# Block attention on eight cores: parameters asked for first, the first half unit loaded and projected in two column pieces

### What does this kernel compute?

```python
y = jnp.einsum('oc,bchw->bohw', w_ptg, x) + b_ptg[None, :, None, None]
# pad y to a multiple of 16 with one more block; pixel_unshuffle by 8, then by 4:
# blocks of 16 tokens (4x4 patches), each token with 1024 features for each of q, k, g
qn = yb[:, :, :OUT_CH]
qt = yb[:, :, OUT_CH:2 * OUT_CH]
g = yb[:, :, 2 * OUT_CH:]
sa = jax.nn.softmax(jnp.einsum('bik,bjk->bij', qn, qt), axis=2)
o = jnp.einsum('bij,bjc->bic', sa, g)
# o is shuffled back to pixels and cut to 504x504
out = jnp.einsum('oc,bchw->bohw', w_out, o) + b_out[None, :, None, None]
return out + x
```

### Which lines change?

The parameters' first columns (51.5 KB) are asked for ahead of any x. The first half of unit 0 then comes in two transfers of 512 KB, each with one half of the columns of every one of the slot's four rows, so that a partition's 8 KB arrive as four runs of 1 KB in each. TensorE waits for a piece and projects it for q, k and g (24 matmuls of 256 columns in all instead of 12 of 512); ScalarE is told of each projection once its second piece is done. Slot 0's first-half semaphore therefore counts one load fewer.

```diff
--- before.py
+++ after.py
@@ -90,6 +90,7 @@
 
         x_loaded = [[sem(f"x_loaded_{s}_{h}") for h in range(HALVES)] for s in range(SLOTS)]
         out_stored = [[sem(f"out_stored_{s}_{h}") for h in range(HALVES)] for s in range(SLOTS)]
+        first_loaded = [sem(f"first_loaded_{i}") for i in range(HALVES)]
         w_loaded = sem("w_loaded")
         rest_loaded = sem("rest_loaded")
         zero_made = sem("zero_made")
@@ -128,6 +129,14 @@
 
             return 16 * (u // SLOTS + 1)
 
+        def loads(u, h):
+
+            return times(u) - (16 if (u % SLOTS, h) == (0, 0) else 0)
+
+        def columns(part, i):
+
+            return part.rearrange("p (r i f) -> p r i f", r=ROWS, i=HALVES)[:, :, i, :]
+
         block = ctx.enter_context(nc.Block())
 
         def dram_part(t, u, h):
@@ -155,8 +164,10 @@
             first = slice(0, at["bias"].stop)
             rest = slice(at["bias"].stop, params.shape[1])
 
-            load(0, 0)
             sp.dma_start(par[:, first], params[:, first]).then_inc(w_loaded, 16)
+            for i in range(HALVES):
+                sp.dma_start(columns(slot_part(0, 0), i),
+                             columns(dram_part(x, 0, 0), i)).then_inc(first_loaded[i], 16)
             load(0, 1)
             sp.dma_start(par[:, rest], params[:, rest]).then_inc(rest_loaded, 16)
             for u in range(1, SLOTS):
@@ -326,7 +337,7 @@
                 for j in range(first, last):
                     h, kind = PROJECTIONS[j]
                     if kind == Q:
-                        pe.wait_ge(x_loaded[u % SLOTS][h], times(u))
+                        pe.wait_ge(x_loaded[u % SLOTS][h], loads(u, h))
                     if u:
 
                         pe.wait_ge(qkg_kept, PARTS * u + j - 1)
@@ -334,6 +345,22 @@
                         mm = nc.tensor.matmul(PS[quarter(r), proj_bank(u, j), 0:row_size(u)], W[:, kind, :],
                                               slot_rows(u, h, r, 1), start=True, stop=True)
                     mm.then_inc(projected, 1)
+
+            def project_first():
+
+                kinds = [j for j, (h, kind) in enumerate(PROJECTIONS) if h == 0]
+                size = row_size(0) // HALVES
+                for i in range(HALVES):
+                    pe.wait_ge(first_loaded[i], 16)
+                    for j in kinds:
+                        for r in range(ROWS):
+                            mm = nc.tensor.matmul(PS[quarter(r), proj_bank(0, j), size * i:size * (i + 1)],
+                                                  W[:, PROJECTIONS[j][1], :],
+                                                  slot_rows(0, 0, r, 1)[:, size * i:size * (i + 1)],
+                                                  start=True, stop=True)
+                        if i == HALVES - 1:
+                            mm.then_inc(projected, 1)
+                return len(kinds)
 
             def score(u):
                 pe.wait_ge(qkg_kept, PARTS * (u + 1))
@@ -376,7 +403,7 @@
                                           start=True, stop=True)
                 mm.then_inc(out_made, 1)
 
-            project(0, 0, PARTS)
+            project(0, project_first(), PARTS)
             score(0)
             pe.wait_ge(rest_loaded, 16)
             project(1, 0, 3)
```

### What does the profiler show before the change?

One profiled execution on the slowest core, in us unless ns is written; L12 is line 12 of the kernel. 1 busy time (PEld: TensorE's weight loads), 2 busy tenths in 40 slices (PEclk: granted clock), 3 DMA queues, 4 the chain that ended last, 5 costly groups with the idle time before them and its releaser, 6 DMA issues.

```text
span 210.3 us, 4551 instructions; the slowest of 8 cores (206.1 to 210.3 us)
## 1 busy us (share of the span) xinstructions
PE 187.2 (89%) x1703; PEld 75.9 (36%) x1703; DVE 129.6 (62%) x176; ACT 90.3 (43%) x206; POOL 1.8 (1%) x10
## 2 busy tenths in 40 slices
PE   6298999999999999999999999999999999976930
PEld 1023433425243434343433425252444343431500
DVE  0003066859577676767676859686776756675590
ACT  2035736362725444453636272635354555722000
POOL 3000000000000000000000000000000000000000
PEclk9759999999999999999999999999999999998896
DMA  5999999999999999999999999999999999997367
GB/s 165 238 312 322 342 340 347 334 348 325 408 293 209 305 330 302 255 372 289 292 375 307 330 333 325 299 335 364 270 376 324 412 368 333 368 365 317 144 288 297
DMA packets 9525, 66.57 MB, mean 316 GB/s; under 512 B 1184, under 2 KB 1312, under 8 KB 5408
## 3 DMA queue, kind: packets, MB, share of 16 engines
q1 hardware_dynamic: 9504, 66.28, 94.0%
HBM read 33.25 MB, written 33.03 MB: 315 GB/s over the span
## 4 chain that ended last, share of the span: by engine, by line
PE 77%; DVE 7%; issue 7%; DMA 4%; ACT 1%; DVEq 1%; SPq 0%; ACTq 0%
PE PS L334 39%; PE PS L374 16%; PE PS L360 10%; PE PS L346 9%; DMA par<-params 4%; DVE OF L274 4%; DVE X L283 3%; PE PS L352 2%; DVEq L43 1%; PE PS L319 1%; ACT QKG L203 1%; ACT QKG L205 0%; ACT QKG L208 0%; ACT E L221 0%; SPq L150 0%
## 5 line engine op out<-in xcount | busy, mean ns | idle before, releaser
L334 PE MATMUL PS<-X,par 128*32 128x512 f32 (+1 forms) x768 | 93.9, 608 | 4.4 <-DMA par<-params 4.1
L283 DVE SCALAR_TENSOR_TENSOR X<-PS,par,X 128x1024 f32<-128x1024 f32 (+1 forms) x64 | 78.1, 1261 | 28.5 <-PE PS L374 28.3
L208 ACT ACTIVATE QKG<-PS,par 128x512 f32<-128x512 f32 (+1 forms) x84 | 55.8, 680 | 66.9 <-PE PS L334 65.7
L334 PEld LDWEIGHTS PS<-X,par 128*32 128x32 f32 x768 | 20.8, 111 | 54.5 <-issue 52.8
L374 PE MATMUL PS<-OF,par 32*128 32x512 f32 (+1 forms) x256 | 37.4, 643 | 2.6 <-DVE X L283 2.1
L360 PE MATMUL PS<-GT,PT 128*128 128x256 f32 x128 | 31.8, 391 | 0.0
L269 DVE STREAM_TRANSPOSE GT<-QKG 128x1024 f32<-128x1024 f32 x16 | 19.3, 1205 | 17.6 <-ACT QKG L208 17.6
L360 PEld LDWEIGHTS PS<-GT,PT 128*128 128x128 f32 x128 | 23.2, 191 | 14.0 <-issue 11.5
L274 DVE STREAM_TRANSPOSE OF<-PS 128x1024 f32<-128x1024 f32 x16 | 19.9, 1241 | 7.7 <-PE PS L360 7.7
L346 PEld LDWEIGHTS PS<-QKG 128*64 128x64 f32 x512 | 16.7, 138 | 19.7 <-issue 19.7
L346 PE MATMUL PS<-QKG 128*64 128x64 f32 x512 | 18.4, 224 | 5.9 <-DVE OF L274 2.7
(11 more groups left out here) (14 smaller groups left out, 15.2 us busy)
## 6 DMA issues: line engine op xcount, KB each, us to landing
X<-x SPq DMA_DIRECT2D x16, 1024.0 KB, 20.0
out<-X SPq DMA_DIRECT2D x16, 1024.0 KB, 23.2
X<-x SPq DMA_DIRECT2D x16, 992.0 KB, 22.8
out<-X SPq DMA_DIRECT2D x16, 992.0 KB, 22.6
par<-params SPq DMA_DIRECT2D x1, 160.0 KB, 10.6
par<-params SPq DMA_DIRECT2D x1, 51.5 KB, 7.5
```

The costliest lines, as they stand in the source:

```text
L208: nc.scalar.activation(kept, made.rearrange("p (c t) -> p c t", c=PARTCOLS), ACT.Identity, bias=bias[:, kind:kind + 1]).then_inc(qkg_kept, 1)
L283: nc.vector.scalar_tensor_tensor(out=place, in0=PS[:, bank:bank + 2, 0:row_size(u)], scalar=bias[:, OUT_BIAS:OUT_BIAS + 1], in1=place, op0 ...
L334: mm = nc.tensor.matmul(PS[quarter(r), proj_bank(u, j), 0:row_size(u)], W[:, kind, :], slot_rows(u, h, r, 1), start=True, stop=True)
```

### What were the times without the change?

| what | before |
|---|---|
| time, median of 3 runs | 212.69 us (211.96 to 214.14) |
| span of the profiled execution, slowest core | 210.3 us (cores: 206.1 to 210.3) |
| TensorE (PE) busy | 187.2 us, 89% |
| VectorE (DVE) busy | 129.6 us, 62% |
| ScalarE (ACT) busy | 90.3 us, 43% |
| DMA queue of the transfers | 66.28 MB, 94.0% of 16 engines' span |
| mean granted TensorE clock, core 6 | 0.966 |
| span of core 0 | 209.3 us |
| 16 of the projections' matmuls at clock 1.00, in core 6's chain at 22.83 us | 1.80 us |

### Faster or slower?

Run time went up by 0.95%.

The changed kernel takes 215.62 us (median of 20 runs, 213.80 to 218.19), the kernel before, in 20 runs beside it, 213.08 us (211.96 to 214.51). The ratio is 1.0095, 95% interval 1.0070 to 1.0121: about 1% slower. Four of the changed kernel's 20 runs are left out of the ratio, because the chip was in a slower state in them, and the other sixteen have a median of 214.91 us; the ratios and the means over runs further down are taken in the same way. The profiled execution spans 213.0 us on its slowest cores, 2 and 5, against 210.3 us before.

What follows compares the result with a forecast made beforehand. TensorE was taken to bound the kernel. Projections ending 1.3 to 2.3 us earlier on core 6, capped by other cores once it gains over one microsecond, gave about -1 us: 211.8 us against 212.69, range 209.8 to 213.9.

Steps and rivals of the forecast that it cites:

- First work at 6.5 to 7.5 us: Start of TensorE's projections: needs only 51.5 KB and half of 1,024 KB, so it begins at 6.5 to 7.5 us.
- The second piece at 9 to 10 us: Load of unit 0's first half: its second column piece was estimated at 9 to 10 us.
- the second half at 12.5 to 13.5: Load of unit 0's other half: with landing and slower packets in 1 KB runs, estimated at 12.5 to 13.5 us.
- Three projections behind it, 2.7 us: TensorE after unit 0's second half lands: three projections take 2.7 us and end at 15.2 to 16.2 us.
- The comparison: End of projections: 1.3 to 2.3 us earlier than core 6's 17.5, nothing or a loss against core 0's 14.6.
- The sum: Whole kernel: about -1 us, as another core sets the end once core 6 gains more than one microsecond.
- later waits do not depend on the start: TensorE's waits after the start: independent of it, so an earlier first score reaches the last store almost unshortened.
- The way to lose that the prediction named: Start of loads: short runs land pieces and later units 2 us later, TensorE waits, kernel takes 214.3 us.

### Why was the prediction wrong?

The prediction was 211.8 us, 1 us faster, in a range to 213.9; the kernel took 215.62 us against 213.08, ratio 1.0095 (1.0070 to 1.0121).

**The main cause.** The loss comes mainly from the runs of 1 KB in which the first half unit is now loaded. They make the x of unit 0's second half land late: with the whole change at 14.05 us on the mean of the cores instead of 11.3. The first half's megabyte now comes in runs of 1 KB, 1,024 packets where there were 128 of 8 KB, and the small transfer of the weights stands ahead of it. With the order alone changed the second half landed at 11.8 us and the kernel took as long as before (ratio 1.001, 0.9976 to 1.0044). With the same order and the same two pieces, but in runs of 4 KB, it landed at 12.45 us, and the kernel was not slower either (0.9969, 0.9923 to 1.0015). So of the 2.75 us, about 0.5 are the order, 0.65 the cutting in two transfers and 1.6 the runs of 1 KB. These are from one profile of each kernel, and two profiles of kernels with the old start differ by 0.4 us (11.3 and 11.7), so only the last share is well clear of the scatter. With the 1 KB pieces alone, the weights behind them, the landing came at 13.3 us and the kernel at 1.0039 (1.0003 to 1.0075). The spans of the eight cores, averaged over the runs in the ratio, say the same more exactly: 208.4 us for the kernel before, 208.9 with the order alone, 208.3 with pieces in runs of 4 KB, 210.0 with the 1 KB pieces alone (standard errors 0.1 to 0.2, all on one chip). Why the queue is slower with short runs at this point is open.

The Trainium skill, "DMA: Bandwidth & Descriptors", section "Rules for kernel authors", advises 128 partitions and at least 1 MiB per DMA for the highest bandwidth. The runs are in line with that, as far as one profile of each form can show it: one megabyte in one transfer with runs of 8 KB let the second half land at 11.8 us, in two transfers with runs of 4 KB at 12.45 us, each with the weights ahead.

**Where it reached the end.** By the profiles before and after, mostly through the transfer queue. TensorE's first score, the first matmuls behind unit 0's projections, starts 1.15 us later (16.74 to 17.89), but 0.91 us of this came back between the first and the last score, and the last add of x, behind which only stores are left, comes 0.24 us later. From the last add to the end of the span, the tail, it is 7.80 us instead of 4.97, and 11.7 us on core 2, whose last add came 1.2 us earlier than before. The sum, 1.15 - 0.91 + 2.83, is the 3.1 us by which the mean span grew. The queue was about 0.6 MB behind at 15 us (3.08 MB moved instead of 3.69). On core 2 its engines were busy for 0.87 of the time from 195 to 201 us, where it had been 0.39 from 195 to 199 us before. With pieces in runs of 4 KB the first score was hardly earlier than with the change, 17.75 us, but the tail was 5.44 us.

The long end on core 2 is uneven. The amount left at the last add, 1.95 MB instead of 1.40, is 1.5 us of work at the 357 GB/s moved just then; but from 205 us on the mean of the 16 engines was busy for 0.42, then 0.19, then 0.08 of the time, so a few engines finished long after the others. How the late start leads to that was not shown. In a repeat of the changed kernel, beside runs of the kernel before that took 211.28 us, the late landing (14.0 us) and the late first score (18.21 us) were there again, but only two cores had long tails, and the ratio was 1.0061 (1.0035 to 1.0086). With 1.5 MB of unit 10's load left out, no core of the changed kernel had a tail over 5.3 us, and it took 0.30% more than the kernel before with the same cut. Averaged over the eight cores and the runs in the ratio the loss was 0.8 us in full and 0.4 us less when lightened, so late traffic carries about half of it there.

Point by point:

- **"First work at 6.5 to 7.5 us" missed.** It began at 8.1 us on the mean (6.8 to 9.2), against 8.5 us before. The estimate put the small transfer of the weights, now ahead of x, at nothing but its 51.5 KB. But the first piece took 6.5 us from issue to landing, and the whole first half in the kernel before had taken 6.2. It is not the short runs that made it late: with the weights behind the same 1 KB pieces the first piece took 4.4 us, and a 4 KB piece behind the weights took 6.8. On core 6 the first 5 us moved 65 GB/s where there had been 154, and with the order alone changed 53. So what half the bytes gave, the transfer ahead took back.
- **The second piece at 9 to 10 us and the second half at 12.5 to 13.5 were missed by half a microsecond each**: 10.55 and 14.05 us. The direction and the reason, slower packets, were right; the size was too small.
- **"Three projections behind it, 2.7 us" held for their length**: 2.78 us. They ended at 16.9 us on the mean instead of the 15.2 to 16.2 forecast.
- **The comparison failed.** The sum set the new end of the projections against 17.5 us, the end on the slowest core before, and saw a gain. But the first scores of the eight cores had begun between 15.5 and 18.5 us, and on the mean of the cores the projections had ended at 15.8 us, in the middle of the 15.2 to 16.2 forecast for after: even the landing that was forecast promised nothing to the mean core. Which core is slow also changed: the changed kernel's slowest were 2 and 5, with first scores at 16.68 and 19.16 us, before at 16.58 and 15.88.
- **The step that cost most was that "later waits do not depend on the start".** From it followed that an earlier first score would reach the last store almost unshortened, and the sum put at nothing what the transfer queue loses. On TensorE only 0.24 of the 1.15 us reached the last add; behind it stand 2.83 us that the sum does not have. The absence of waits for x on TensorE does not say that the transfer queue has room. Its packets had filled 0.94 of its engines' time over the span of core 6, and the loss came out behind the last add, where only the stores are left.
- **The way to lose that the prediction named** (short runs lower the load rate, everything lands 2 us later, TensorE waits at the second half and at unit 1, 214.3 us) is what happened in its first half. The second half unit landed 2.75 us later and TensorE waited for it, on core 0 for 1.58 us. But no core waited for x of unit 1, and the time went into the tail, which this way did not count either. A loss of over 1% had been given a chance of 0.14.

**What stays open.** The 0.9 us that came back between first and last score. In the kernel before, one group of eight out-projection matmuls at about 55 us took 2.06 us on core 2 (first row), in the changed kernel 1.14 us (second row):

```profile
55.18 2.06 PE L374 MATMUL PS<-OF,par 32*128 32x512 f32 x8
```

```profile
55.21 1.14 PE L401 MATMUL PS<-OF,par 32*128 32x512 f32 x8
```

Seven of the eight cores of the kernel before have such a long group between 54 and 58 us (1.50 to 2.33 us), and no core has one there in any of the five profiles with pieces. The three kernels profiled without pieces take 168.24 to 168.40 us from first to last score, the five with pieces 167.32 to 167.82. No run was made to find what stalls TensorE there. It is also open why a few engines end late, why the tail was long on seven cores in one profile of the changed kernel and on two in the other, and what the changed kernel itself takes on the chip on which its parts were run alone.

### What carries over to other kernels?

Cut a first transfer along its long contiguous runs, not across them; here pieces with runs of 4 KB cost no time and pieces with runs of 1 KB cost the kernel 0.4 to 1.0%. Ask what the second transfer loses when the first is split: the first work can only be used up to the landing of what comes next. Where a queue is near full over the whole span, look for its idle time near the end before calling a slower start harmless, and compare a forecast with all cores of the profile, not with the slowest alone.

### What was not expected of the hardware?

- The small transfer put first lands 1.9 us after its issue (core 0), alone at the head of the queue, but x behind it comes late enough to undo that. The whole first half plus the weights were there at 8.4 us in this order and at 8.25 us in the old one. With this order alone core 0 moved 53 GB/s in its first 5 us, where the kernel before had moved 180.
- The Trainium skill, "DMA: Bandwidth & Descriptors", section "Specifications", gives 512 B as the smallest transfer for line rate. This case's runs differ for a queue that is starting up: with the same order and the same two transfers of 512 KB, runs of 1 KB put the landing of the next transfer at 14.05 us and runs of 4 KB at 12.45 us, and the measurement decides. In the first 11 us a packet of 1 KB took 46 ns in the median of all cores of the changed kernel and a packet of 8 KB 313 ns in the kernel before, so eight of the short ones take 368 ns.
- Two transfers of 512 KB with runs of 1 KB kept SyncE issuing for 1.32 us, with runs of 4 KB for 0.89 us.
- At the end of the changed kernel, core 2's queue ran from 207 to 209 us at a DMA share of 0.19 and 79 GB/s. That is the work of about 3 of the 16 engines, still behind when the others had finished.
